# Attention and mixture of experts on eight cores: shared expert one group later, the first groups in an order by hand, x loads as steps with twelve places, weight casts in blocks, constants in two loads

## The chip, the cores and the metric

One Trainium2 chip, eight cores. Each core runs the same program on its own sequence of 2048 tokens (x is 8 x 2048 x 1024), with all weights read from memory; nothing is exchanged. A core has TensorE (PE, matrix products), VectorE (DVE), ScalarE (ACT), GpSimd (POOL) and SyncE (SP, which here only issues transfers), each running its own list of instructions in order and waiting on semaphores. Sixteen DMA engines move data for SP, ACT and POOL. The metric is the device time of the slowest core, in microseconds.

## The reference, cut to what matters

```
x = x + attention(layernorm(x))
x = x + ffn(layernorm(x))

attention(x):                      # retention, 16 heads of 64
  q, k, v = per-head products of x with wq, wk, wv
  scores  = (q k^T) * D            # D: causal decay, one gamma a head
  norm    = groupnorm(scores v) * gn_scale + gn_bias
  gate    = x w1
  return (silu(gate) + norm) w2

ffn(x):                            # 8 experts of 1024, the best 2 a token
  probs    = softmax(x router_w);  topw, topi = top_k(probs, 2)
  routed   = sum over the chosen experts e of topw * silu(x w1[e]) w2[e]
  shared   = silu(x gate_w) * (x up_w) down_w
  return routed + sigmoid(x shared_gate_w) * shared
```

## The kernel before

The 2048 tokens of a core are 16 tiles of 128, two tiles make a group of 256. All work is cut into named steps, and one list, ORDER, holds them. Each engine walks the whole list and emits its own part of each step, so the list sets the order on all engines at once. Semaphores carry the data dependences; a matrix product that finds its inputs unready holds all of PE.

For a tile `t` the steps are: `st1` (DVE: mean and variance; POOL: the power -0.5), `ln1` (ACT: normalise), `tr1` (PE: transpose; ACT: copy out). For a group `g`: `q` (PE, ACT). For a tile and half of the heads `h`: `v` and `sc` (PE: v and scores; DVE: scale and causal mask), `intra` (PE: scores by v plus state; ACT), `upd` (state). `gate` is the product with w1, 16 matrix products a step; `gnst` the group norm's statistics. Then a second part: `turn`, `bc` (DVE: norm, plus gate), `om` (the product with w2; DVE adds it to x in place), `st2`, `ln2` (x2 rows, which SP also stores to memory as x2rd), `tr2`, `rt` (router). `first` to `rows` choose the experts on DVE, `sct` scatters each token's number into lists in memory (POOL). The shared expert is `gu` (four steps a group, 32 matrix products each), `dn` and `dadd` (four each); `dadd` ends a tile, and SP stores it to the output. `cast` (POOL) converts an expert weight block from fp32 to bf16, memory to memory, for the expert part, 48 times 512 KB.

The list of the attention part is made by `attention_order`: stage `s` holds the first part of group `s` (t1), the second part of group `s-1` (t2), the choice of experts of `s-2` (r), the shared expert of `s-2` (b) and the statistics and transposes of group `s+1` (t0). The table AT gives every step a place in the stage as a fraction; steps are sorted by it. `turning_order` is written out and leads from attention to the experts: last second part, last choices, shared expert of groups 6 and 7, then `lists` (read the lists) and the gathers. Then come the experts, one after another, each `l1` (L712), `l2` (L728).

x is held in NX = 10 places (xr). `load_x(t)` for t of 10 or more first waits on SP until output tile t-10 is stored from the same place. It is called in step `st1` for tile t+2. SP issues in order: what stands behind such a wait waits too. The weights w1a, w2a, wgu, wdn and the first expert's are cast by POOL's DMAs straight into SBUF, in rows of 1024 elements (wgu: 2048). Ten small tables of constants are ten loads. Zero rows (zrow, 1280 KB) and empty lists (padm) are written to memory in step `setup`, right after the first tiles. The first 16384 bytes of each SBUF partition are kept for the descriptors of POOL's DMAs.

## Time and profile before

| | us |
|---|---|
| median of 3 runs | 738.39 |
| lowest, highest | 730.42, 746.17 |
| profiled execution, its own time | 735.96 |
| span of its slowest core | 734.4 |
| spans of the eight cores | 719.3 to 734.4 |
| PE busy on the slowest core | 660.1 (90%) |
| DVE, ACT, POOL busy | 326.3, 280.4, 240.7 |

The profile is of one execution, on the slowest core, core 5. The span runs from its first to its last instruction. A busy time is the sum over an engine's instructions; a matrix product that runs at half clock is busy for longer. "L712" is line 712 of the kernel, the one that issues the instruction; PE stands for matrix products, DVE, ACT and POOL for the other engines, SPq for a transfer that SP issues. P is PSUM.

### The profile page before, as it was taken

What the parts mean: (1) busy time and instruction counts of PE and PEld (TensorE: products, weight loads), DVE (VectorE), ACT (ScalarE), POOL (GpSimd) and SP (SyncE); (2) the same over time, 40 slices, a digit from 0 to 9 for tenths busy, and PEclk for the clock granted to TensorE, in tenths of its full rate; (3) what the DMA queues carried; (4) which work ended last, traced back from release to release, by engine and by line L of the source; (5) the groups of instructions that cost most, each with busy time, mean ns of one, the idle gap of its engine ahead of it and who ended that gap; (6) DMA issues with size and microseconds to landing.
All of it is one profiled execution on the core that took longest, in us unless ns stands there. A gap on an engine that the chain in (4) does not pass through costs nothing.

```text
span 734.4 us, 15912 instructions; the slowest of 8 cores (719.3 to 734.4 us)
## 1 busy us (share of the span) xinstructions
PE 660.1 (90%) x5736; PEld 446.3 (61%) x5736; DVE 326.3 (44%) x888; ACT 280.4 (38%) x482; POOL 240.7 (33%) x227
## 2 busy tenths in 40 slices
PE   2388799999899998599998898999999999999995
PEld 2265476675775865466766565757566665748462
DVE  3547657767767764665766763201010010214000
ACT  2364622733625425326314210333433333333332
POOL 1334401613523333223025034333424243431403
PEclk9898989999999999799999999999999999999998
DMA  8999999999999999999933926999999999997628
GB/s 192 224 214 155 165 173 115 133 136 138 155 150 131 132 146 147 136 105 102 167 48 98 191 59 186 310 265 282 258 296 194 286 240 261 241 257 170 94 37 133
DMA packets 48579, 127.14 MB, mean 173 GB/s; under 512 B 6880, under 2 KB 7264, under 8 KB 48496
## 3 DMA queue, kind: packets, MB, share of 16 engines
q0 software_dynamic: 30064, 68.22, 65.4%
q1 hardware_dynamic: 18000, 56.75, 24.7%
q10 hardware_dynamic: 432, 1.08, 0.6%
q8 instruction: 50, 0.82, 0.4%
q14 instruction: 33, 0.27, 0.1%
HBM read 132.96 MB, written 58.11 MB: 260 GB/s over the span
## 4 chain that ended last, share of the span: by engine, by line
PE 61%; DMA 21%; issue 5%; ACT 5%; DVE 4%; POOL 1%; SPq 1%; DVEq 0%; another core or an unknown queue 0%; POOLq 0%; ACTq 0%
PE P L712 17%; PE P L728 15%; DMA out<-xr 11%; DMA xr<-x 9%; PE P L676 7%; PE P L632 5%; PE P L517 4%; PE P L688 3%; PE P L699 2%; PE P L738 2%; DVE stt L778 1%; ACT x L1112 1%; ACT sq L1086 1%; PE P L547 1%; PE P L571 1%
## 5 line engine op out<-in xcount | busy, mean ns | idle before, releaser
L712 PE MATMUL P<-xst,ew 128*128 128x288 bf16 x1024 | 132.8, 286 | 1.9 <-DVE xst L1015 1.9
L676 PE MATMUL P<-x2T,wgu_sb 128*128 128x256 bf16 x1024 | 120.9, 278 | 3.2 <-DMA wgu_sb<-wgu 1.9
L712 PEld LDWEIGHTS P<-xst,ew 128*128 128x128 bf16 x1024 | 97.7, 98 | 28.4 <-issue 5.0
L676 PEld LDWEIGHTS P<-x2T,wgu_sb 128*128 128x128 bf16 x1024 | 100.0, 100 | 20.2 <-issue 5.8
L728 PE MATMUL P<-ew,hT 128*128 128x512 bf16 x512 | 111.8, 379 | 0.0
L1015 DVE COPY xst<-P 128x1024 bf16<-128x1024 bf16 (+1 forms) x40 | 25.3, 638 | 187.0 <-PE P L699 187.0
L1217 POOL TENSOR_TENSOR rstd<-gtmp,mhalf 128x16 bf16<-128x16 f32 x16 | 46.8, 2924 | 129.9 <-DVE gtmp L839 129.9
L1148 ACT ACTIVATE hT<-P 128x288 bf16<-128x288 f32 x128 | 51.5, 412 | 91.0 <-PE P L712 76.4
L728 PEld LDWEIGHTS P<-ew,hT 128*128 128x128 bf16 x512 | 50.0, 98 | 58.9
L1267 POOL DMA_INDIRECT out<-yb,meta x32 | 50.4, 1575 | 104.2 <-ACT yb L1159 104.2
L1159 ACT ACTIVATE yb<-P,meta 128x512 f32<-128x512 f32 x64 | 44.1, 689 | 69.1 <-PE P L728 69.1
L1187 POOL TENSOR_TENSOR mv<-mv,mhalf 128x1 f32<-128x1 f32 x32 | 17.8, 555 | 147.9 <-DVE mv L782 147.9
L517 PE MATMUL P<-xnt,w1a_sb 128*128 128x256 bf16 x512 | 64.6, 282 | 0.0
L688 PE MATMUL P<-wdn_sb,sgu 128*128 128x512 bf16 x256 | 61.6, 387 | 0.9 <-DVE sgu L983 0.9
L1251 POOL DMA_INDIRECT xs<-x2rd,meta x40 | 38.7, 967 | 66.8 <-PE P L699 53.7
L632 PE MATMUL P<-w2a_sb,gate 128*128 128x512 bf16 x256 | 57.8, 379 | 0.8 <-DVE gate L861 0.8
L1073 ACT ACTIVATE gate<-P 128x512 bf16<-128x512 f32 x32 | 19.1, 597 | 102.1 <-PE P L517 102.1
L517 PEld LDWEIGHTS P<-xnt,w1a_sb 128*128 128x128 bf16 x512 | 50.3, 101 | 9.6 <-issue 0.4
L778 DVE BATCH_NORM_STATS2 stt<-xr 128x6 f32<-128x512 f32 x64 | 41.0, 683 | 30.7 <-DMA xr<-x 30.5
L1141 ACT ACTIVATE sgs<-P 128x512 bf16<-128x512 f32 x32 | 19.0, 595 | 62.4 <-PE P L676 50.9
L632 PEld LDWEIGHTS P<-w2a_sb,gate 128*128 128x128 bf16 x256 | 24.0, 98 | 28.2 <-issue 1.2
L828 DVE TENSOR_TENSOR pb<-P,tri_sb 128x512 bf16<-128x512 f32 x64 | 41.1, 683 | 0.0
(137 smaller groups left out, 826.2 us busy)
## 6 DMA issues: line engine op xcount, KB each, us to landing
wbd<-we POOLq DMA_DIRECT2D x48, 512.0 KB, 77.5
ew<-wbd SPq DMA_DIRECT2D x12, 2048.0 KB, 26.4
xr<-x SPq DMA_DIRECT2D x16, 512.0 KB, 18.3
out<-xr SPq DMA_DIRECT2D x16, 512.0 KB, 19.1
stage<-wl SPq DMA_DIRECT2D x8, 1024.0 KB, 30.2
wgu_sb<-wgu POOLq DMA_DIRECT2D x1, 4096.0 KB, 66.9
x2rd<-x SPq DMA_DIRECT2D x16, 256.0 KB, 16.3
ew<-we POOLq DMA_DIRECT2D x2, 2048.0 KB, 21.6
```

What stands on the lines that cost most here:

```text
L517: mm = e.matmul(bank[:, GT * j:GT * j + GT], w1a[:, 1024 * k + 128 * mm_:1024 * k + 128 * mm_ + 128], xnt[g % 2][:, GT * k:GT * k + GT], s ...
L632: mm = e.matmul(bank[:, :], gate[g % 2][:, GT * k + 128 * i:GT * k + 128 * i + 128], w2a[:, 1024 * k + 512 * h:1024 * k + 512 * h + 512], ...
L676: mm = e.matmul(bank[:, GT * j:GT * j + GT], wgu[:, 2048 * k + col:2048 * k + col + 128], x2T[g % 2][:, GT * k:GT * k + GT], start=(k == 0 ...
L688: mm = e.matmul(bank[:, :], sgu[:, GT * k + 128 * i:GT * k + 128 * i + 128], wdn[:, 1024 * k + 512 * h:1024 * k + 512 * h + 512], start=(k ...
L712: mm = e.matmul(bank[:, 0:HC], ew[e_ % 3][:, 1024 * k + 128 * f_:1024 * k + 128 * f_ + 128], xst[e_ % 2][:, CAP * k + HC * c:CAP * k + HC ...
L728: mm = e.matmul(bank[:, :], hT[e_ % 2][:, CAP * k + 128 * i:CAP * k + 128 * i + 128], ew[e_ % 3][:, 8192 + 1024 * k + 512 * h:8192 + 1024 ...
L778: e.bn_stats(sv[:, 6 * h:6 * h + 6], xr[t % NX][:, 512 * h:512 * h + 512]).then_inc(s_bn, 1)
L828: e.tensor_tensor(dst[:, 512 * j:512 * j + 512].rearrange("p (s f) -> p s f", s=4), bank_of(*step, j=j)[:, :].rearrange("p (s f) -> p s f" ...
L1148: e.activation(hT[e_ % 2][:, CAP * f_ + HC * c:CAP * f_ + HC * c + HC], bank_of(*step)[:, 0:HC], AF.Silu).then_inc(empty(*step)[0], 1)
L1159: e.mul(yb[q % 4][:, 512 * h:512 * h + 512], bank_of(*step)[:, :], metaf[:, 2 * q + 1:2 * q + 2]).then_inc(empty(*step)[0], 1)
L1217: e.tensor_tensor(rstd[:, q:q + 16], gtmp[:, 16 * i:16 * i + 16], mhalf[:, 0:16], ALU.pow).then_inc(s_rs, 1)
L1267: e.indirect_dma_start(out=dout[:, :], out_offset=bass.IndirectOffsetOnAxis(ap=meta[:, 2 * q:2 * q + 1], axis=0), in_=yb[q % 4][:, :], in_ ...
```

## The change

1. `attention_order`: the first groups come from a new function `front_order`, a list written out by hand; the sorted stages begin at 2. The shared expert runs in stage s for group s-3 (was s-2), from stage 3 on. The fractions of AT are the same. `turning_order` now holds the shared expert of groups 5, 6 and 7.
2. x loads from tile 4 on are steps of their own, `xl`. NX is 12. Tiles 4 and 5 follow `setup`, tiles 6 to 9 stand in `front_order`, tiles 10 to 15 stand at 0.35 and 0.5 of stages 3, 4 and 5. A load of tile 6 to 11 waits until tile t-3 is normalised; from tile 12 on it waits for the output of tile t-12.
3. The space comes from `dynamic_dma_scratch_size=8192`: half of what was kept for POOL's descriptors.
4. w1a, w2a, wdn and the first expert's weights are laid out by the host as four blocks of 128 rows by 2048 elements and cast from these.
5. vtab, etab, tri, sel are one table `con`; stri, ones, rcon, gns, gnb are another, `con2`.
6. The zero rows and the empty lists are written in a new step `zero`, behind the loads of tiles 8 and 9; the wait for them moves from `tr2` of tile 0 to the load of tile 11.

```diff
-NX = 10
+NX = 12
...
+    "x": (0.35, 0.5),
...
+def front_order():
...
+    casts = [("cast", 1, w_, q) for w_ in range(2) for q in range(4)]
+    order = [st1(0), ln1(0), ("score",), tr1(0), st1(1), ln1(1), ("center",), tr1(1), ("setup",), ("xl", 4), ("xl", 5),
+             *[("q", 0, m) for m in range(4)], *att(0, 0), *att(0, 1), st1(2),
+             ("intra", 0, 0), ("upd", 0), *att(1, 0), ln1(2), ("intra", 0, 1), *att(1, 1), st1(3), casts[0],
+             gate(0, 0), ("gnst", 0), ("intra", 1, 0), ("upd", 1), gate(0, 1), ("intra", 1, 1), tr1(2), ln1(3),
+             gate(0, 2), ("xl", 6), ("xl", 7), tr1(3), ("gnst", 1), gate(0, 3), casts[1],
+             *[("q", 1, m) for m in range(4)], *att(2, 0), ("turn", 0), *att(2, 1), gate(1, 0),
+             ("intra", 2, 0), ("upd", 2), ("bc", 0, 0), ("bc", 0, 1), ("intra", 2, 1), st1(4), casts[2], ln1(4),
+             *att(3, 0), gate(1, 1), ("bc", 0, 2), ("gnst", 2), *att(3, 1), ("bc", 0, 3), st1(5), ln1(5),
+             ("intra", 3, 0), ("upd", 3), ("om", 0, 0), ("intra", 3, 1), ("om", 0, 1), tr1(4)]
+    order += [gate(1, 2), ("om", 1, 0), ("st2", 0), ("gnst", 3), ("om", 1, 1), ("ln2", 0), casts[3], ("st2", 1),
+              ("xl", 8), ("xl", 9), ("zero",), tr1(5), ("tr2", 0), ("ln2", 1), gate(1, 3), ("rt", 0), ("tr2", 1),
+              *casts[4:]]
+    return order, [("rt", 1)]
...
-            put(s, "b", [[("gu", s - 2, m)] for m in range(4)]
-                + [down_steps(s - 2, i, h) for i in range(2) for h in range(2)])
...
+        if s >= 3:
+            put(s, "b", [[("gu", s - 3, m)] for m in range(4)]
+                + [down_steps(s - 3, i, h) for i in range(2) for h in range(2)])
...
+            if 2 * s + 4 < NT:
+                put(s, "x", [[("xl", 2 * s + 4)], [("xl", 2 * s + 5)]])
...
-    nc = bass.Bass("TRN2", target_bir_lowering=False)
+    nc = bass.Bass("TRN2", target_bir_lowering=False, dynamic_dma_scratch_size=8192)
...
-        e.dma_start(out=w1a[:, :].rearrange("p (k f) -> p k f", k=8), in_=by_rows(dw1a[:, :])).then_inc(s_w1a, 16)
+        e.dma_start(out=quarters(w1a[:, :]), in_=by_quarters(dw1a[:, :, :])).then_inc(s_w1a, 16)
...
-            if t >= 4:
-                w.wait_ge(*empty("score", j=0))
-                w.wait_ge(*empty("score", j=1))
+            if t in (4, 5):
                 w.wait_ge(s_vbd, 2)
+            elif 6 <= t < NX:
+                w.wait_ge(s_xn, t - 3)
+            if t == NX - 1:
+                w.wait_ge(s_pre, 16)
+                w.wait_ge(s_pad, 16)
...
-        for to, of in ((vtab, dvtab), (tri, dtri), (etab, detab), (sel, dsel)):
-            e.dma_start(out=to[:, :], in_=of[:, :]).then_inc(s_con, 16)
+        e.dma_start(out=con[:, :], in_=dcon[:, :]).then_inc(s_con, 16)
...
-            if n == "setup":
+            if n == "zero":
...
-            elif n == "st1":
-                (t,) = a
-                if 4 <= t + 2 < NT:
-                    load_x(t + 2)
+            elif n == "xl":
+                load_x(*a)
```

How the instructions move, at three places. First DVE at the start, before, behind the centring of wv (BN_STATS on xr_127 and xr_128 are the statistics of tiles 2 and 3, the product into vt is `v`, the one into pb is `sc`):

```order
L807 TENSOR_SCALAR half_57<-half_57 128x8
L778 BN_STATS stt<-xr_127 128x6 x2
L780 BN_AGGR mv<-stt 128x2
L782 TENSOR_SCALAR mv<-mv 128x1
L778 BN_STATS stt<-xr_128 128x6 x2
...
L788 SCALAR_TENSOR_TENSOR mv<-mv 128x1 x2
L815 TENSOR_TENSOR vt_95<-P,vtab_sb 128x512
L828 TENSOR_TENSOR pb_97<-P,tri_sb 128x512 x2
```

The same place now (tile 2 is xr_120, tile 3 xr_121):

```order
L841 TENSOR_SCALAR half_55<-half_55 128x8
L849 TENSOR_TENSOR vt_90<-P,con_sb 128x512
L862 TENSOR_TENSOR pb_92<-P,con_sb 128x512 x2
L849 TENSOR_TENSOR vt_90<-P,con_sb 128x512
L862 TENSOR_TENSOR pb_93<-P,con_sb 128x512 x2
L812 BN_STATS stt<-xr_120 128x6 x2
...
L849 TENSOR_TENSOR vt_91<-P,con_sb 128x512
L862 TENSOR_TENSOR pb_94<-P,con_sb 128x512 x2
```

Tile 0's v and scores now come ahead of the statistics of tile 2, and tile 1's first half ahead of those of tile 3.

Second SP, before, from the loads of tiles 8 and 9 to those of tiles 10 and 11 (x_0 and x_1 are the x2 rows of an even and an odd tile, xr_125 and xr_126 the places of tiles 0 and 1):

```order
L1294 DMA xr_133<-x 128x1024
L1294 DMA xr_134<-x 128x1024
L1320 DMA x2rd<-x_0_113 128x1024
L1327 DMA out<-xr_125 128x1024
L1320 DMA x2rd<-x_1_114 128x1024
L1294 DMA xr_125<-x 128x1024
L1327 DMA out<-xr_126 128x1024
L1294 DMA xr_126<-x 128x1024
```

And now, from the same loads to those of tiles 12 and 13 (places xr_118 and xr_119):

```order
L1326 DMA xr_126<-x 128x1024
L1326 DMA xr_127<-x 128x1024
L1340 DMA x2rd<-zrow 128x5x1024
L1343 DMA metad<-padm 128x272
L1349 DMA x2rd<-x_1_107 128x1024
...
L1356 DMA out<-xr_118 128x1024
L1349 DMA x2rd<-x_1_107 128x1024
L1356 DMA out<-xr_119 128x1024
L1326 DMA xr_118<-x 128x1024
L1326 DMA xr_119<-x 128x1024
```

Both stores now stand ahead of both loads; the zero rows and empty lists stand ahead of the x2 rows of tile 1.

Third PE in the turn, before, from the transpose of tile 14 to the gathers (eye by x is `tr2`, rout is `rt`, wdn is `dn`, wgu is `gu`, eye by xs is the first expert's transpose):

```order
L642 MATMUL P<-eye_sb,x_0_113 128x128 x8
L653 MATMUL P<-rout_sb,x2T_122 128x9 x8
L642 MATMUL P<-eye_sb,x_1_114 128x128 x8
L688 MATMUL P<-wdn_sb,sgu 128x512 x8
L653 MATMUL P<-rout_sb,x2T_122 128x9 x8
L688 MATMUL P<-wdn_sb,sgu 128x512 x16
...
L688 MATMUL P<-wdn_sb,sgu 128x512 x8
L676 MATMUL P<-x2T_122,wgu_sb 128x256 x128
L688 MATMUL P<-wdn_sb,sgu 128x512 x32
L699 MATMUL P<-eye_sb,xs_147 128x128 x8
```

And now:

```order
L676 MATMUL P<-eye_sb,x_0_106 128x128 x8
L722 MATMUL P<-wdn_sb,sgu 128x512 x8
L687 MATMUL P<-rout_sb,x2T_115 128x9 x8
L676 MATMUL P<-eye_sb,x_1_107 128x128 x8
L722 MATMUL P<-wdn_sb,sgu 128x512 x8
...
L710 MATMUL P<-x2T_114,wgu_sb 128x256 x32
...
L710 MATMUL P<-x2T_114,wgu_sb 128x256 x96
L722 MATMUL P<-wdn_sb,sgu 128x512 x32
L710 MATMUL P<-x2T_115,wgu_sb 128x256 x128
L722 MATMUL P<-wdn_sb,sgu 128x512 x32
L733 MATMUL P<-eye_sb,xs_142 128x128 x8
```

A `dn` product now stands between a transpose and its router product, and one more group's shared work stands ahead of the first expert.

## Rows read from the trace of the kernel before

**Rows 1.** Cores side by side: span, mean granted clock of PE.
```profile
core 4: 723.6 us, clock 0.977
core 5: 734.4 us, clock 0.971
```

**Rows 2.** Page, DMA engines' busy share in tenths, 40 slices of 18.4 us.
```profile
DMA  8999999999999999999933926999999999997628
```

**Rows 3.** Stretches, core 5: length; busy of PE, PEld, DVE, ACT, POOL; clock, DMA share, GB/s.
```profile
22.30:35.50 13.20, 3.87 (x32) 2.55 (x33) 5.38 (x15) 3.44 (x6) 5.26 (x14) 0.77 1.14 236
35.50:82.46 46.96, 39.75 (x442) 27.07 (x443) 30.08 (x65) 25.39 (x41) 17.20 (x16) 0.88 1.01 179
...
211.12:259.04 47.92, 46.46 (x468) 33.13 (x469) 35.23 (x103) 22.27 (x36) 17.98 (x18) 1.00 1.02 136
259.04:319.42 60.38, 48.52 (x469) 33.90 (x470) 35.14 (x103) 22.15 (x36) 17.30 (x17) 0.92 1.04 140
...
393.88:458.10 64.22, 56.04 (x430) 38.29 (x431) 39.54 (x132) 10.25 (x17) 22.54 (x24) 0.97 0.60 131
458.10:734.40 276.30, 268.13 (x1960) 170.78 (x1960) 33.17 (x53) 100.65 (x200) 95.41 (x73) 0.99 0.90 221
```

**Rows 4.** Instructions in order of time: start, us; in brackets idle before, releaser.
```profile
35.50 1.01 PE L492 MATMUL P<-eye_sb,xn 128*128 128x128 bf16 x8 [9.33 <-ACT xn L1052]
...
298.53 1.29 DVE L778 BATCH_NORM_STATS2 stt<-xr 128x6 f32<-128x512 f32 x2 [13.28 <-DMA xr<-x]
...
300.65 0.59 PE L531 MATMUL P<-v_bd,xnt 128*128 128x128 bf16 x4 [9.21 <-DVE lg L872]
...
420.11 0.34 PE L653 MATMUL P<-rout_sb,x2T 128*128 128x9 bf16 x8 [1.35 <-ACT x2T L1123]
421.25 0.61 PE L642 MATMUL P<-eye_sb,x 128*128 128x128 bf16 x8 [0.80 <-ACT x L1112]
```

**Rows 5.** Transfers that SP issues, in order of time: start, us of issuing.
```profile
2.46 1.29 SPq L1300 DMA_DIRECT2D vtab_sb<-vtab  x1
...
5.67 1.58 SPq L1294 DMA_DIRECT2D xr<-x  x2
...
82.39 4.54 SPq L1320 DMA_DIRECT2D x2rd<-x  x2
...
254.96 1.34 SPq L1327 DMA_DIRECT2D out<-xr  x1
276.81 0.33 SPq L1294 DMA_DIRECT2D xr<-x  x1
```

**Rows 6.** Groups by line: busy us, mean ns | idle before.
```profile
L828 DVE TENSOR_TENSOR pb<-P,tri_sb 128x512 bf16<-128x512 f32 x64 | 41.1, 683 | 0.0
```

**Rows 7.** DMA issues: count, KB each, us from issue to landing.
```profile
wgu_sb<-wgu POOLq DMA_DIRECT2D x1, 4096.0 KB, 66.9
...
w1a_sb<-w1a POOLq DMA_DIRECT2D x1, 2048.0 KB, 30.0
...
x2rd<-zrow SPq DMA_DIRECT2D x1, 1280.0 KB, 19.6
...
metad<-padm SPq DMA_DIRECT2D x1, 136.0 KB, 20.7
```

**Rows 8.** One stage by line: L676, L688 (PE, PEld), L983, L992 (DVE).
```profile
211.12:259.04 47.92, 14.66 (x128) 12.21 (x128) 1.00 1.02 136
...
211.12:259.04 47.92, 7.59 (x32) 2.89 (x32) 1.00 1.02 136
...
211.12:259.04 47.92, 2.77 (x4) 1.00 1.02 136
...
211.12:259.04 47.92, 3.00 (x4) 1.00 1.02 136
```

**Rows 9.** Tile wbd: issue ns min/median/max, first and last start; landing us.
```profile
L1223 POOL DMA_DIRECT2D wbd<-we x48: 679/706/787, 34.1 to 334.8; - x48
...
DMA to landing us min/median/max: 50.4/77.5/102.1
```

162 lines of the change are left out of this document (86 added, 76 removed).

## The prediction

> **What bounds the kernel now.** I first looked at the cores side by side [rows 1]. The program ends when its slowest core ends: core 5 takes 734.4 us, core 4 only 723.6, with the same program. So I looked for what core 5 has more, and for what all have. Next the page's DMA line [rows 2]: the DMA engines are full until about slice 21 (385 us), so a transfer in that stretch is late by its queue, not by its size. Then I cut core 5 by stages [rows 3]. A steady stage takes 47.92 us with TensorE (PE) busy 46.46; the stage at 259.04 takes 60.38 with no more work. The first 13.20 us after the first projections hold 3.87 us of PE; the 46.96 after them hold 39.75 at a granted clock of 0.88; the turn from attention to experts, 64.22 us, holds 56.04. So outside the long stage PE bounds the kernel, with three leaks: the start, the turn, and on some cores x.
>
> The waits in order of time [rows 4] name the leaks. At 35.50 PE has stood 9.33 us: its next step is the transpose of tile 2, whose x has just landed. At 300.65 it has stood 9.21 us behind VectorE (DVE), which at 298.53 had waited 13.28 us for x of tile 15. In the turn it stands 1.35 and 0.80 us for ScalarE's copy between a tile's transpose and its router product, and for the layer norm before the next transpose.
>
> Why x is late is in SyncE's own order [rows 5]: the store of output tile 5 is issued at 254.96, then the load into its place must wait for it and goes out at 276.81, 21.9 us later; it lands 21.7 us after that, as 298.53 shows. Store and load are in one chain, and the second tile's store stands behind the first tile's load.
>
> **The change, part by part.** The sum is made on core 4, which has no such x stall in PE and so ends last once core 5's is gone; core 5 is then checked.
>
> *Twelve places, loads as steps.* A load now waits for the output of 12 tiles before instead of 10, and is issued after both stores of a pair, some 0.35 and 0.50 of a stage into the stage (the numbers of the diff), so about 0.6 and 0.53 of 47.92 us before its statistics: 29 and 25 us. The load took 21.7 us under full DMA. The chain store, load, store, load is gone; what is left of the wait for the second store is at most 21.9 - 0.36 x 48 = 5 us, on SyncE alone. So core 5's long stage falls by 60.38 - 47.92 = 12.5 us. On core 4: 0.
>
> *First groups by hand, constants in one load.* DVE no longer has the statistics of tiles 2 and 3 ahead of tile 0's masks, and PE no longer has tile 2's transpose ahead of tile 1's projections and scores. The four constant loads (issued from 2.46, before x of tile 2 at 5.67 [rows 5]) become one, so x of tiles 2 and 3 goes out some 2.5 us earlier in the same queue. What can now run in the hole is tile 0's and tile 1's masks on DVE, 8 halves of scores at 0.68 us [rows 6] and 4 v of the same width, 8.2 us. The first gate product still waits for w1a, which took 30.0 us from its issue near the start [rows 7]. So not the whole 9.33 us comes back: nothing if x still decides, all of it at best. I take 6, since the gates, which now follow the transpose at 35.50, could begin some 3 us before it, with some 3 us of scores and intra products done by then.
>
> *The stretch after it*, 46.96 us, has 7.2 us of PE idle and a clock of 0.88, which stretches 39.75 us of work by about 3 to 5. The new order puts a gate product between most dependent pairs. Gain between 0 and 10; I take 4, as groups 0 and 1 stay alone with each other.
>
> *Shared expert three groups behind.* This moves work, it removes none. From stage 2 go 14.66 + 7.59 = 22.25 us of PE and 2.77 + 3.00 = 5.8 us of DVE [rows 8]; both go to the turn. Stage 2 then holds 46.46 - 22.25 = 24.2 us of PE but 35.23 - 5.77 = 29.5 us of DVE, so **DVE becomes its bound**. Were it still bound by PE it would take 25.7 us. It takes at least 29.5, and at most 46 if DVE is busy only 64% of it, as in the stretch 35.50 to 82.46. The cost of the lag is therefore 3.8 to 20 us. I take 8: a stage of 34 us, DVE busy 87%, PE 71%, since three groups now run side by side and the later ones have no load to wait for.
>
> *The turn.* Its PE idle is 64.22 - 56.04 = 8.2 us. A `dn` product now stands between each transpose and router product: 1.35 + 0.80 us go, and with a whole group of shared work behind the lists the small waits near the gathers go too. Gain 2 to 8; I take 3, because the waits of the shared products for DVE stay.
>
> *Weight casts in blocks of 128 by 2048.* wgu already comes in 2048-element rows: 4096 KB in 66.9 us, 61 KB a us. w1a by 1024: 2048 KB in 30.0, 68 KB a us [rows 7]. So wider rows are not faster here. w1a at wgu's rate would land 3.5 us later, at best some us earlier. I take 0: the gates have w1a in time either way, and wgu is now first used in stage 3.
>
> A rule speaks against this part. These rates do not show how two queues share an engine. By the Trainium skill, "DMA: Bandwidth & Descriptors", Queues, rings and completion order, each DMA engine takes turns between queues a packet at a time; wider casts would then leave x fewer turns a microsecond. By that rule alone tiles 2 and 3 would land later and the 6 us of the start would be 0; it is a rival below.
>
> *The zero rows* (1280 KB) and the empty lists move from the start to after the loads of tiles 8 and 9. They took 19.6 and 20.7 us [rows 7]. Now x2 rows of tile 1 are stored behind them in one queue, ScalarE waits for that store before the layer norm of tile 3, and GpSimd waits for the lists before its first scatter. The first x2 rows went out at 82.39 [rows 5], now some 6 us sooner; the zero rows follow behind 1024 KB of x, each load 21.7 us at worst as above, so the store lands between 76 + 20 = 96 and 76 + 20 + 21.7 = 118 us. The layer norm is wanted near 76 + 34 = 110, a stage later. I take 0, bound 10.
>
> *Half the area for GpSimd's descriptors*: 0; its bound is the last rival.
>
> Sum on core 4: 723.6 - 6 - 4 + 8 - 3 = 718.6 us. On core 5: 734.4 - 12.5 - 5 = 717. The profiled time is 735.96 for a span of 734.4, so 1.6 lies around it: **720 us**. The profiled execution lies 2.4 us under the median of the three runs, 738.39; against that median 720 is 2.5% less. What this measurement can tell from no change is about 2%, 15 us: the line is at 723.6.
>
> **Rivals.**
> *DVE holds stage 2 to its old length.* For it: DVE is busy 73% of a full stage and 64% of the uncovered stretch, and the order within stage 2 was laid out with shared products as filler. Against: x waits for nothing there. Cost 20 instead of 8: 732, no change that can be told.
> *The front pays in full.* The hole gives 9, the stretch 8, the lag costs 5, the turn gives 6: 723.6 - 18 + 1.6 = 707.
> *Other traffic decides.* x of tiles 2 and 3 as late as now (6 us back; the packet rule would do this), or the zero rows hold ScalarE by up to 10: 726 to 730.
> *The loads stay late.* If 25 us do not suffice for a 21.7 us load behind a store, one core keeps most of its 12.5 us: 717 + 12 + 1.6 = 730. The full DMA line speaks for it, the margin of 3 us against.
> *Slower: GpSimd is held when it issues casts.* The casts took up to 102.1 us to land, 48 of them issued in 301 us, so up to 16 were under way at once; the longest issue was 0.79 us, so the old area held all of them [rows 9]. If half of it holds fewer than these 16, GpSimd stands in the issue until a cast lands, one each 6 to 7 us, eight a stage: a stage of 52 to 55 us instead of 47.92, and its powers for the layer norms late. Five stages: 20 to 36 us, 740 to 756. It decides from 16 casts; for it nothing but the halving, against it that the four weights are cut into half as many pieces. The size of that area by the Trainium skill ("SBUF — State Buffer", SBUF size: 192, 224, or 256?) is 16 KiB a partition, kept for the rings of software descriptors; how many casts that is no row shows.
>
> **Chances.** Forecast (713 to 727) 0.42; the front in full 0.16; DVE holds stage 2 0.14; other traffic 0.12; loads late 0.07; GpSimd held 0.09. Under 723.6 lie two thirds or more of the forecast (0.32) and the front in full (0.16): faster 0.48. Slower than 753 would be only part of the held case, but with other late surprises on eight cores I leave it 0.07. No change: 0.45. The range leaves out the held case and half of the best: 704 to 736.
>
> **What would show it.** Right: no PE wait of over 3 us after 40 us behind x on any core; spans of the cores within 5 us; first gate products before 35 us; stage 2 (the one without wgu products after the first router products) of 33 to 36 us, PE busy about 0.7 of it; stages 3 to 6 at 47.9; no wait of the router product on ScalarE's copy in the turn; the experts unchanged near 276.30 us [rows 3]. Wrong: a DVE wait on x over 5 us late in attention, a ScalarE wait on the store of x2 rows near 107, GpSimd issues of casts over 1 us, or stage 2 over 40 us. What moves the total most is stage 2 and which core is last.

## The result and the profile after

The changed kernel takes 751.74 us (median of 4 runs, 748.02 to 754.0), the kernel before 739.2 in the runs beside them. The ratio is 1.020 with a 95% interval of 1.015 to 1.026: **slower by 2.0%**, where 720 us was forecast. The interval excludes no change; whether the loss is over or under 2% it does not tell. In some executions the cores of one die run at a lower clock and the time is some per cent longer; ratios and intervals leave these out. The profiled execution took 751.34 us. Its spans, against [rows 1]:

```profile
core 3: 738.4 us, clock 0.968
...
core 6: 732.1 us, clock 0.972
core 7: 749.8 us, clock 0.960
```

The core that was slowest before, core 5 with 734.4, has 738.6 now, and core 3 went from 719.3 to 738.4. Lines of this part are from the profile of the changed kernel, where the same code stands some 34 lines lower than before: L676 is the transpose of x2, L710 and L722 the shared expert's products, L1146 ScalarE's second layer norm.

The first table of numbers to look at is not one of the profile's but is made from it: when PE starts certain steps (with the first weight load, up to 0.3 us ahead of the first product), taken as the mean over the eight cores, and the differences. "To tile 0" ends at the transpose of x2 of tile 0; the stretch "0 to 2" is what the prediction calls stage 2; "12 to experts" is the turn, from the transpose of tile 12 to the first expert product. All in us.

| kernel | to tile 0 | 0 to 2 | 2 to 4 | 4 to 12 | 12 to experts | experts | mean span | slowest |
|---|---|---|---|---|---|---|---|---|
| before | 81.4 | 49.1 | 48.4 | 196.7 | 71.0 | 277.8 | 724.4 | 734.4 |
| changed | 81.9 | 38.6 | 51.9 | 192.5 | 96.9 | 279.2 | 741.0 | 749.8 |
| difference | +0.5 | -10.5 | +3.5 | -4.2 | +25.9 | +1.4 | +16.6 | +15.4 |

The front gained nothing, stage 2 gained 10.5, the stage after it lost 3.5, the stages with the x loads gained 4.2 in the mean (9 on core 5, whose long stage is 50.4 us for 60.4), the turn lost 25.9 and the experts 1.4. That is the whole result. The same by windows on core 3, a core without a large disturbance in either profile. First the kernel before (start and end of the window, us, then busy us and number of instructions of PE, PEld, DVE, ACT and POOL, the granted TensorE clock, DMA share, GB/s): from the first projection to the transpose of tile 0, stage 2, the next, and the turn.

```profile
22.11:81.15 59.04, 43.65 (x475) 29.70 (x476) 35.43 (x79) 28.85 (x46) 22.44 (x30) 0.86 1.07 196
81.15:128.50 47.35, 44.97 (x459) 32.21 (x460) 33.21 (x98) 22.73 (x37) 13.43 (x14) 1.00 1.03 150
128.50:176.40 47.90, 46.44 (x469) 33.11 (x468) 35.15 (x103) 22.27 (x36) 18.00 (x18) 1.00 1.03 147
368.70:441.20 72.50, 60.80 (x488) 42.52 (x488) 42.98 (x142) 14.74 (x23) 25.20 (x26) 0.98 0.85 148
```

And the changed kernel, the same four and the experts:

```profile
24.78:81.93 57.15, 42.83 (x483) 29.80 (x483) 35.16 (x79) 29.99 (x49) 18.71 (x23) 0.91 1.04 184
81.93:120.31 38.38, 30.45 (x300) 19.48 (x301) 28.89 (x92) 18.48 (x29) 17.02 (x22) 0.82 1.02 167
120.31:174.00 53.69, 48.51 (x459) 33.98 (x460) 34.29 (x102) 23.10 (x37) 17.98 (x18) 0.90 1.00 130
364.50:459.47 94.97, 81.68 (x647) 57.92 (x647) 48.88 (x150) 17.16 (x27) 24.90 (x26) 0.98 0.66 125
459.47:738.40 278.93, 269.86 (x1960) 171.41 (x1960) 33.69 (x53) 100.98 (x200) 95.23 (x73) 0.98 0.92 219
```

Read the PE column with its count. Stage 2 lost 159 of the profile's 459 PE entries, but only 14.5 us of 44.97 busy, and 9.0 us of 47.35 of time. What is left runs at a mean clock of 0.82, with 8 us of idle PE. The turn got the same 159 (647 for 488), with 20.9 us more busy PE, and took 22.5 longer. The experts are as they were on this core; on core 2 they take 285.4 us, where no core of the kernel before took over 279.5.

The waits of the changed kernel on core 3 (start, us, engine, line, operation; in brackets the idle time before it and what ended it):

```profile
44.59 0.61 PE L526 MATMUL P<-eye_sb,xn 128*128 128x128 bf16 x8 [1.23 <-ACT xn L1086]
...
61.18 0.26 PE L581 MATMUL P<-qt,xnt 64*128 64x128 bf16 x1 [3.48 <-DVE pb L862]
...
81.93 0.61 PE L676 MATMUL P<-eye_sb,x 128*128 128x128 bf16 x8 [2.75 <-ACT x L1146]
...
86.06 0.61 PE L676 MATMUL P<-eye_sb,x 128*128 128x128 bf16 x8 [1.59 <-ACT x L1146]
...
128.74 1.01 PE L676 MATMUL P<-eye_sb,x 128*128 128x128 bf16 x8 [4.18 <-ACT x L1146]
...
418.56 1.65 PE L710 MATMUL P<-x2T,wgu_sb 128*128 128x256 bf16 x7 [5.22 <-DVE xr L1026]
```

Against [rows 4]: the wait of 8 to 9 us ahead of tile 2's transpose is gone (1.23 us now, at 44.59), and in its place stand waits of 3.48, 2.34 (at 67.01), 2.75 and 1.59 us, none of them on x. From the first projection to the transpose of tile 0, PE is idle 14.3 us (57.15 less 42.83) for 15.4 (59.04 less 43.65): the idle time has moved more than it has gone. The wait at 128.74 and that at 418.56 are new. The first of the two comes from ScalarE, and ScalarE's own row says why, with SyncE's issues beside it:

```profile
127.35 1.24 ACT L1146 ACTIVATE x<-xr,mv 128x1024 bf16<-128x1024 f32 x1 [4.10 <-DMA x2rd<-x]
```

```profile
82.17 1.30 SPq L1326 DMA_DIRECT2D xr<-x  x2
83.55 0.47 SPq L1340 DMA_DIRECT2D x2rd<-zrow  x1
84.12 0.65 SPq L1343 DMA_DIRECT2D metad<-padm  x1
85.88 2.67 SPq L1349 DMA_DIRECT2D x2rd<-x  x1
```

The layer norm of tile 3 waits until the x2 rows of tile 1 have left its buffer, and their store, issued at 85.88, stands behind two x loads and the zero rows. The zero rows took twice as long to land as in [rows 7] (38.9 for 19.6 us), and the weights of the shared expert less (50.9 for 66.9; in the kernel before it was 60.2 on core 3 itself), as the DMA issues of core 3 show:

```profile
wgu_sb<-wgu POOLq DMA_DIRECT2D x1, 4096.0 KB, 50.9
...
x2rd<-zrow SPq DMA_DIRECT2D x1, 1280.0 KB, 38.9
```

### The profile page after: what moved, and what is told of

It is laid out like the page before. It is cut to its first block, busy times and chain, and to the rows that moved or that the text cites. A ratio compares the mean times of both kernels' runs of the same rounds, so it can differ in the third digit from the quotient of the medians.

```text
span 749.8 us, 15918 instructions; the slowest of 8 cores (732.1 to 749.8 us)
## 1 busy us (share of the span) xinstructions
PE 667.8 (89%) x5736; PEld 450.4 (60%) x5736; DVE 326.8 (44%) x888; ACT 281.2 (38%) x482; POOL 240.0 (32%) x227
## 3 DMA queue, kind: packets, MB, share of 16 engines
q1 hardware_dynamic: 16992, 56.75, 26.3%
## 4 chain that ended last, share of the span: by engine, by line
PE 74%; DMA 8%; issue 5%; ACT 5%; DVE 5%; another core or an unknown queue 1%; POOL 1%; DVEq 0%; SPq 0%; POOLq 0%; ACTq 0%
PE P L746 17%; PE P L762 15%; PE P L710 14%; PE P L722 6%; PE P L666 6%; DMA x2rd<-x 5%; PE P L551 5%; DMA xr<-x 2%; PE P L733 2%; PE P L772 2%; DVE stt L812 1%; PE P L581 1%; ACT x2T L1154 1%; PE P L655 1%
## 5 line engine op out<-in xcount | busy, mean ns | idle before, releaser
L746 PE MATMUL P<-xst,ew 128*128 128x288 bf16 x1024 | 134.4, 288 | 2.5 <-DVE xst L1049 2.5
L710 PE MATMUL P<-x2T,wgu_sb 128*128 128x256 bf16 x1024 | 121.2, 279 | 6.4 <-DVE xr L1026 6.2
L710 PEld LDWEIGHTS P<-x2T,wgu_sb 128*128 128x128 bf16 x1024 | 100.4, 100 | 23.8 <-issue 8.8
L762 PEld LDWEIGHTS P<-ew,hT 128*128 128x128 bf16 x512 | 50.1, 98 | 58.8
L722 PE MATMUL P<-wdn_sb,sgu 128*128 128x512 bf16 x256 | 60.9, 386 | 2.6 <-DVE sgu L1017 2.6
L666 PE MATMUL P<-w2a_sb,gate 128*128 128x512 bf16 x256 | 59.8, 387 | 2.7 <-DVE gate L895 2.7
L812 DVE BATCH_NORM_STATS2 stt<-xr 128x6 f32<-128x512 f32 x64 | 41.0, 682 | 11.3 <-DMA xr<-x 11.1
L1017 DVE TENSOR_TENSOR sgu<-P,sgs 128x512 bf16<-128x512 f32 x32 | 22.1, 691 | 45.3 <-PE P L710 34.0
## 6 DMA issues: line engine op xcount, KB each, us to landing
out<-xr SPq DMA_DIRECT2D x16, 512.0 KB, 18.4
```

Of the source, the lines that this page charges most:

```text
L666: mm = e.matmul(bank[:, :], gate[g % 2][:, GT * k + 128 * i:GT * k + 128 * i + 128], w2a[:, 1024 * k + 512 * h:1024 * k + 512 * h + 512], ...
L710: mm = e.matmul(bank[:, GT * j:GT * j + GT], wgu[:, 2048 * k + col:2048 * k + col + 128], x2T[g % 2][:, GT * k:GT * k + GT], start=(k == 0 ...
L722: mm = e.matmul(bank[:, :], sgu[:, GT * k + 128 * i:GT * k + 128 * i + 128], wdn[:, 1024 * k + 512 * h:1024 * k + 512 * h + 512], start=(k ...
L746: mm = e.matmul(bank[:, 0:HC], ew[e_ % 3][:, 1024 * k + 128 * f_:1024 * k + 128 * f_ + 128], xst[e_ % 2][:, CAP * k + HC * c:CAP * k + HC ...
L762: mm = e.matmul(bank[:, :], hT[e_ % 2][:, CAP * k + 128 * i:CAP * k + 128 * i + 128], ew[e_ % 3][:, 8192 + 1024 * k + 512 * h:8192 + 1024 ...
L812: e.bn_stats(sv[:, 6 * h:6 * h + 6], xr[t % NX][:, 512 * h:512 * h + 512]).then_inc(s_bn, 1)
```

## The experiments

Theory A: the lag of the shared expert is what costs. Stage 2 was bound by PE with the shared products as filling; without them it is held by other steps, at a lower clock, and falls far less than the work that left, while the turn, PE-bound already, takes all of it. Smaller terms beside it: the zero rows, an add behind the routing chain, wide weight packets. Theory B: the hand order of the first groups, or other traffic, costs. Each kernel was profiled and timed against the kernel before on its chip. In the same measure as above:

| kernel | to tile 0 | 0 to 2 | 2 to 4 | 4 to 12 | 12 to experts | experts | mean span | median us, ratio [95%] |
|---|---|---|---|---|---|---|---|---|
| e1_lag2 | 81.2 | 50.0 | 48.0 | 192.4 | 71.7 | 281.2 | 724.5 | 730.9, 0.986 [0.982, 0.991] |
| e5_x | 81.2 | 49.6 | 47.9 | 193.2 | 71.9 | 279.8 | 723.7 | 733.9, 0.990 [0.985, 0.994] |
| e2_lag3 | 82.1 | 38.6 | 47.5 | 198.7 | 98.2 | 279.7 | 744.8 | 754.3 (744.4 to 758.2), no interval |
| e3_rows | 83.5 | 39.3 | 47.4 | 192.7 | 96.3 | 278.8 | 738.0 | 748.1, 1.010 [1.006, 1.015] |
| e4_zero | 82.1 | 38.7 | 47.6 | 193.7 | 96.8 | 278.6 | 737.5 | 748.9, 1.017 [1.008, 1.025] |
| e7_dve | 81.5 | 40.3 | 50.3 | 195.2 | 96.0 | 278.8 | 742.2 | 750.6, 1.018 [1.009, 1.027] |
| e8_dadd | 81.2 | 38.7 | 50.4 | 194.8 | 88.9 | 279.6 | 733.5 | 747.6, 1.013 [1.003, 1.024] |
| e9_planned | 82.7 | 49.3 | 48.0 | 192.6 | 70.8 | 280.0 | 723.3 | 733.6, 0.994 [0.989, 0.998] |
| e10_fill | 79.9 | 38.7 | 48.7 | 194.5 | 97.3 | 279.4 | 738.6 | 745.8, 1.009 [1.004, 1.015] |
| e11_best | 80.4 | 48.4 | 48.7 | 195.1 | 72.4 | 278.8 | 723.7 | 734.2, 0.995 [0.990, 1.000] |
| e12_planned | 81.0 | 49.5 | 48.2 | 193.4 | 73.5 | 279.2 | 724.8 | 732.4, 0.993 [0.989, 0.997] |
| e13_tidy | 81.0 | 38.6 | 47.5 | 192.0 | 93.8 | 282.6 | 735.5 | 744.9, 1.002 [0.998, 1.005] |

A stretch of one profile is sharper than the total: stretches 0 to 2 and 2 to 4 repeat within 0.3 us where nothing disturbs them (0 to 2 is 38.6 to 38.7 us in six kernels with the lag of three), while the slowest of eight cores moves by several us from run to run.

### The lag undone in the changed kernel

```
-        if s >= 3:
-            put(s, "b", [[("gu", s - 3, m)] for m in range(4)]
-                + [down_steps(s - 3, i, h) for i in range(2) for h in range(2)])
+        put(s, "b", [[("gu", s - 2, m)] for m in range(4)]
+            + [down_steps(s - 2, i, h) for i in range(2) for h in range(2)])
...
```

The turning order is again that of the kernel before.

> The changed kernel with the shared expert two groups behind again, its turn in the old order; all else as changed. Theory A (the lag costs what it uncovers): with three groups behind, stage 2 (from the transpose of tile 0 to that of tile 2) fell only from 54.1 to 50.9 us, VectorE being in the way, and the turn grew by 22.3 us. With two behind stage 2 is 53 to 55 us again, the turn 65 to 68, and the slowest core ends 17 to 21 us before the changed kernel's: 729 to 735 us. Theory B (the hand order of the first groups or other traffic is what costs): the turn shrinks, but the stretch to tile 2 or the steady stages stay longer than in the kernel before, and the whole stays above 742 us.

The figures for stage 2 in that text don't reach to the transpose of tile 2 as it says. On core 3 the 54.1 us run from the transpose of tile 0 to the router product of tile 3; the 50.9 us of the changed kernel run on to its first shared product, at 132.81, and to the router product of tile 3 it is 49.2. Its turn begins at the router product of tile 12. In the measure of the table stage 2 was 47.4 and is 38.4 on that core. The same holds for the figures expected of e2_lag3.

Measured: 730.9 us, ratio 0.986 [0.982, 0.991]; the mean span falls by 16.5 us, the slowest core by 19.2. The turn is 71.7 for 96.9. Core 3, stage 2, the next and the turn:

```profile
82.20:131.10 48.90, 45.68 (x451) 32.67 (x452) 33.12 (x99) 21.62 (x34) 17.00 (x22) 0.97 1.00 156
131.10:179.10 48.00, 46.54 (x470) 33.12 (x469) 35.40 (x104) 22.32 (x36) 18.00 (x18) 1.00 0.99 147
374.50:445.60 71.10, 60.90 (x487) 41.98 (x487) 43.15 (x142) 14.75 (x23) 24.90 (x26) 0.98 0.73 142
```

PE is busy 45.68 of 48.90 us again, at a clock of 0.97. By the measure of the expectation stage 2 is 55.7 us on core 3 and the turn 67.1. Theory A holds for what the lag costs, theory B falls: with everything else of the change in place the kernel is faster than the one before. The gain is that of the slowest core (730.6 for 734.4); the mean span is the same (724.5 for 724.4).

What makes core 0 the last here lies in the experts, 285.0 us on it and 279 to 280 on five of the others. VectorE waits for a part of a late expert's weights, its copy for the next product stands behind that, and PE waits for the copy; the same comes again at 671, and by then core 0 is some 7 us behind core 2:

```profile
663.04 1.29 DVE L1058 CAST ew<-stage 128x1024 bf16<-128x1024 f32 x2 [7.13 <-DMA stage<-wl]
```

```profile
665.08 1.14 PE L745 MATMUL P<-xst,ew 128*128 128x288 bf16 x8 [2.54 <-DVE xst L1048]
```

Core 2 of the changed kernel and cores 2 and 4 of e13_tidy have such a wait (3.10, 6.22 and 6.51 us) between 674 and 690 us; no core of the kernel before has one of over 1.5 us there. Why these loads are late was not tried.

### Twelve places and x steps alone, then the lag on top

```
-NX = 10
+NX = 12
...
+        if s >= 2 and 2 * s + 4 < NT:
+            put(s, "x", [[("xl", 2 * s + 4)], [("xl", 2 * s + 5)]])
```

The descriptor area is 8192 here too, since the two places need the room.

> The kernel before with twelve places for x, with loads as steps of their own from tile 8 on, and with the descriptor area of 8192; nothing else. Theory A: the wait of 13 us for x on the slow cores goes, each steady stage takes 47.9 us on all cores, and the slowest core comes to what the others had: 722 to 728 us of span, where the kernel before has 734 to 739. Theory B (the transfer is late by its queue, whatever place it has): a stage over 55 us stays on some core, and the time is within 4 us of the kernel before.

Measured: ratio 0.990 [0.985, 0.994]. In the kernel before, VectorE waited for x between 90 and 400 us on every core, from 2.6 us in all on core 4 to 15.9 on core 5; here no core has such a wait, nor has the changed kernel. The slowest core came to 729.5 us, a little above the range given: the long stretch of another core now has a different cause. On core 2 PE stands in tile 14's stage, with nothing in the profile that it waits for:

```profile
312.54 0.29 PE L552 MATMUL P<-qt,xnt 64*128 64x128 bf16 x1 [4.71 <-issue]
```

Such waits fall on other cores in every profile (0 to 11 us on a core between 90 and 400 us), also in the kernel before.

> The one before it with the shared expert three groups behind, stages and turn as in the changed kernel; start, casts and constants as before. Theory A: 17 to 21 us more than with two groups behind, with stage 2 at 50 to 52 us and the turn at 87 to 90. Theory B (the lag is free, and the hand order or the traffic costs): less than 6 us more.

The edit is the changed kernel's lag and its turning order, put on the kernel e5_x. Measured: 744.8 for 723.7 in the mean, +21.1, at the upper edge of theory A. Stage 2 gives 11.1 and the stage after it 0.4; the turn takes 26.3; the stages from tile 4 on take 5.5, about half of it in waits without a named cause. The other pair that differs in the lag, the changed kernel and e1_lag2, shows nothing there (192.5 and 192.4), so these 5.5 us are not shown to be the lag's. The lag costs 16 us or more in this kernel too, which has none of the hand order.

### Casts by rows

```
-        e.dma_start(out=quarters(w1a[:, :]), in_=by_quarters(dw1a[:, :, :])).then_inc(s_w1a, 16)
+        e.dma_start(out=w1a[:, :].rearrange("p (k f) -> p k f", k=8), in_=by_rows(dw1a[:, :])).then_inc(s_w1a, 16)
...
```

The other four weights alike.

> The changed kernel with every weight cast by rows of 1024 again in place of blocks of 2048. Theory A (wide packets of the first projection's weights delay the small loads beside them): the weights for the score matrix and x of tile 1 land 1.4 and 2.7 us earlier, the first projections begin 2 to 3 us earlier, and the whole is 2 to 3 us shorter. Theory B (the start is late for its new order, not for the packets): both times as in the changed kernel, within 1 us, and so the whole.

Measured: the first projection starts at 21.4 us in the mean for 23.7, as theory A has it, but the transpose of tile 0 comes at 83.5 for 81.9. On core 4 the transpose of tile 1 and the first gate product:

```profile
18.63 1.01 PE L526 MATMUL P<-eye_sb,xn 128*128 128x128 bf16 x8 [4.48 <-ACT xn L1086]
...
34.68 1.65 PE L551 MATMUL P<-xnt,w1a_sb 128*128 128x256 bf16 x7 [5.18 <-DMA w1a_sb<-w1a]
```

and in the changed kernel, the same transpose on the same core:

```profile
22.12 1.01 PE L526 MATMUL P<-eye_sb,xn 128*128 128x128 bf16 x8 [7.45 <-ACT xn L1086]
```

So blocks cost x of tile 1 3.5 us and give w1a 5.2 us (27.6 for 32.8 from issue to landing), and the hand order, whose gates start at 31 to 34 us, needs w1a more. The trade is even to slightly good; of what was expected, the earlier projections came true and the shorter front did not. By the Trainium skill, "DMA: Bandwidth & Descriptors", SWDGE vs HWDGE vs iDMA, a DMA engine goes round-robin between its queues and switches only at packet boundaries. The trace agrees: x of tile 1 pays those 3.5 us, and in the first 30 us of core 4 GpSimd's queue moved 2.10 MB in 825 packets with the blocks, 1.94 MB in 945 with the rows.

The mean span is still 3.0 us shorter, because the pause at 128.74 is missing here: the zero rows land in 33.7 us for 38.9 on core 3, early enough.

### The zero rows earlier

```
-             gate(0, 2), ("xl", 6), ("xl", 7), tr1(3), ...
+             gate(0, 2), ("xl", 6), ("xl", 7), ("zero",), tr1(3), ...
...
-              ("xl", 8), ("xl", 9), ("zero",), tr1(5), ...
+              ("xl", 8), ("xl", 9), tr1(5), ...
```

> The changed kernel with the zero rows and the blank row numbers written some 30 us earlier (after the loads of tiles 6 and 7, not after those of 8 and 9), so that they are ahead of no store of x2 rows. Theory A: the 38.9 us from their issue to their landing held back the store of tile 1, ScalarE's next write to that buffer and TensorE's transpose of tile 3 (4.2 us on core 3 at 128.74), after which TensorE's clock stood lower; the stretch from the transpose of tile 2 to that of tile 4 falls from 53 to 47.4 us on the six cores that have it, and the slowest core ends 4 to 6 us earlier. Theory B (the pause has another cause, or the stretch is bound by VectorE): it stays within 1 us of 53, and the whole too.

Measured: the stretch 2 to 4 takes 47.4 to 48.0 us on all eight cores, where six had 52.7 to 53.7. The mean span falls by 3.4 us, the slowest core by 6.6, a little over the 4 to 6 expected; between the medians (748.9 and 751.7) the intervals do not tell a difference. On core 3 the stretch is

```profile
119.50:167.00 47.50, 46.08 (x459) 32.76 (x460) 34.09 (x102) 22.81 (x37) 17.99 (x18) 0.96 1.02 134
```

against 53.69 us with 48.51 busy at a clock of 0.90. Of the 6.2 us, 4.2 were the pause, and PE was busy 2.4 us longer with the same products at the lower clock after it. Theory A holds.

### More work for VectorE in stages 2 and 4

```
+            if n in ("choose", "choose2", "count", "weights", "weights2", "ranks", "places", "rows") and a[0] in (0, 2):
+                w.wait_ge(s_con, 16)
+                w.wait_ge(s_dm, more[0])
+                e.tensor_reduce(dmy[:, :], con[:, 0:512].rearrange("p (t c) -> p t c", t=8), AXX, ALU.max).then_inc(
+                    s_dm, 1)
+                more[0] += 1
```

> The changed kernel with eight more reductions of VectorE (128x512 f32 to 128x8, an estimated 0.6 us each, 5 us in all) in the routing steps of group 0, which run in stage 2, and as many in those of group 2, in stage 4. They compute nothing that is used. Theory A (without the shared expert's products stage 2 is bound by VectorE): the stretch from the transpose of tile 0 to that of tile 2 grows by 4 to 5 us from 38.4, while the later one, where TensorE is the bound, stays at 47.9. Theory B (stage 2 is bound by the chain of dependent steps or by TensorE, as before): neither grows by over 1.5 us.

The added operations, by line (number, ns, first and last start):

```profile
L806 DVE TENSOR_REDUCE dmy<-con_sb x16: 674/679/686, 91.3 to 221.0; 128x8 f32<-128x512 f32 x16
```

Seven of the eight of group 0 stand, on core 3, ahead of VectorE's last step for the layer norm that the transpose of tile 2 waits for (it starts at 119.56): 4.8 us of work. Over all cores the stretch grew by 1.8 us (40.3 for 38.6). In stage 4, where PE is the bound and all 5.4 us lie inside, it grew by 0.5 us in the mean (49.1 for the changed kernel's 48.6). So the sign of theory A is right and its size is not: the stretch grew by some 40% of the work added, less than the 4 to 5 us of theory A and a little more than the 1.5 us of theory B. VectorE is one part of what holds stage 2, and not its one bound.

### The adds of the turn ahead of the routing chain

```
-  f7, c7, d7, ("dn", 5, 1, 0), ("dn", 5, 1, 1), gu6[0], w7, n7, ("dadd", 5, 1, 0), gu6[1], k7, p7, o7, v7, *s7,
-  ("lists",), ("dadd", 5, 1, 1), gu6[2], gu6[3]
+  ("dn", 5, 1, 0), f7, c7, d7, ("dn", 5, 1, 1), ("dadd", 5, 1, 0), gu6[0], w7, n7, ("dadd", 5, 1, 1), gu6[1],
+  k7, p7, gu6[2], o7, v7, *s7, gu6[3], ("lists",)
```

> The changed kernel with the last adds of group 5's shared expert and the last products of group 6's moved ahead of routing steps in VectorE's order in the turn. Theory A: TensorE's wait of 5.2 us behind VectorE's add at 418.56 goes, the turn is 3 to 5 us shorter, and the slowest core ends as much earlier. Theory B (the routing chain then ends as much later, and the experts wait for it): the wait goes, but the first expert product starts within 1 us of where it did.

Measured: the turn takes 88.9 for 96.9 us, more than the wait of 5.2 us and more than the 3 to 5 expected; the mean span falls by 7.4 us. On core 0:

```profile
358.20:446.20 88.00, 78.93 (x641) 57.21 (x646) 48.66 (x150) 17.12 (x27) 24.75 (x26) 1.00 0.76 139
```

The PE order did not change, only that of VectorE's adds and shared steps against its routing steps. Theory A, and more than it: PE stood behind an add that stood behind VectorE's routing steps. Against the kernel before, the turn is now 17.9 us longer with 22.25 us more PE work in it.

### Hand order against the table

The changed kernel with the table of the kernel before for all groups, two groups behind, zero rows in the setup step (so the place of the zero rows changes with the order).

> The changed kernel with the steps of all groups placed by the table again, as in the kernel before (shared expert two groups behind, zero rows in the setup step), so that of the change the constants in two loads, the block casts, the x steps and the twelve places are left. Against the one with two groups behind and the hand order (730.9 us, ratio 0.986) it shows the hand order alone. Theory A (the hand order only trades the wait for tile 2 for seven smaller ones and holds the stretch from the transpose of tile 0 to that of tile 2 at 49 to 50.6 us): the transpose of tile 0 comes at 80 to 82 us as there, the stretch after it takes 47.4 to 48.5, and the whole is 2 to 4 us shorter, 726 to 730. Theory B (the hand order saves time): 733 or more.

Measured: 723.3 for 724.5 us in the mean of the spans, medians of 733.6 and 730.9 with intervals that overlap. The median is theory B's figure and the mean points the other way: no difference between the two orders can be told. The stretch 0 to 2 is 47.4 us on two cores, 48.7 on one and 50.1 to 50.3 on five, with no wait to set them apart. The clock does. Core 0, then core 1, each from 4 and 8 us after its transpose of tile 0:

```profile
86.40:90.40 4.00, 2.98 (x37) 2.10 (x36) 2.57 (x11) 3.37 (x9) 3.73 (x3) 0.71 1.03 195
90.40:94.40 4.00, 4.00 (x21) 2.81 (x21) 2.73 (x9) 3.00 (x4) 3.11 (x5) 0.50 1.03 187
```

```profile
83.80:87.80 4.00, 3.05 (x43) 2.27 (x42) 2.50 (x10) 3.35 (x9) 3.59 (x3) 1.00 1.06 222
87.80:91.80 4.00, 4.00 (x46) 3.36 (x44) 3.51 (x12) 3.54 (x5) 3.22 (x5) 1.00 1.03 186
```

The same steps, at nearly the same busy share ahead of them; one core falls to half clock (1.2 GHz) and gets through 21 PE entries in 4 us, the other stays at 2.4 GHz and gets through 46. The stretches of the cores differ by the 2.8 us or so that this costs. The kernel before has the same split: 47.4 to 47.5 us on cores 0 to 3, 50.2 and more on cores 4 to 7.

### Unused products in the waits

```
+MORE = {("gnst", 0): 8, ("tr1", 3): 4, ("v", 3, 0): 7, ("om", 0, 0): 9, ("tr2", 0): 10, ("tr2", 1): 6, ("rt", 0): 4, ...}
...
+            if step in MORE:
...
+                w.wait_ge(*bank_free(*step))
...
+                for _ in range(MORE[step]):
+                    e.matmul(bank[:, 0:512], a_bd[:, 0:128], a_bd[:, 0:512], start=True, stop=True, ...)
```

> The kernel e4_zero with products of the same two tiles, 128x512 each and never used, put into the bank of nine steps ahead of their work, 61 in all, where TensorE waits in the first groups and in stage 2 (13.4 us of work at full clock, for waits of 1.1 to 3.5 us each). Theory A (the pauses let TensorE's clock fall to half, and the work after them then takes twice as long; this is much of what the hand order and the lag lost): the granted clock from 54 to 95 us goes from 0.5 to 0.7 in the low stretches to near 1.00, the transpose of tile 0 comes at 77 to 79 us in place of 82.1, and the stretch from there to tile 2's takes 34 to 36.5 in place of 38.7. Theory B (both are bound by the chain of VectorE's and ScalarE's steps): the clock rises and neither stretch changes by over 1 us. Theory C (the added products cost as work): both grow by 2 us or more.

Measured, against e4_zero: the transpose of tile 0 comes at 79.9 for 82.1, stage 2 stays at 38.7. Core 3 from 54 to 66 us, and the whole of stage 2:

```profile
54.00:58.00 4.00, 2.53 (x30) 1.80 (x27) 2.94 (x8) 0.83 (x1) 1.26 (x2) 1.00 1.09 197
58.00:62.00 4.00, 2.29 (x39) 1.59 (x40) 4.00 (x10) 0.90 (x2) 1.22 (x1) 0.71 0.97 158
62.00:66.00 4.00, 4.00 (x11) 1.44 (x11) 3.56 (x9) 0.00 (x0) 1.78 (x2) 0.50 1.03 170
79.40:117.80 38.40, 33.70 (x324) 20.49 (x325) 28.86 (x92) 18.59 (x29) 17.12 (x22) 0.91 1.03 158
```

Stage 2 took 38.4 us on core 3 at a clock of 0.82 (the changed kernel), 38.6 at 0.87 (e4_zero) and 38.4 at 0.91 (here): theory B there. Nor did it grow by the added products, so PE's work does not hold it either. In the front the filling gave 2.2 us of the 3 to 5 expected, and half clock still came at 60 us. The clock is a term of the front, and not what sets stage 2.

> The changed kernel with the shared expert two groups behind (as e1_lag2), the early zero rows (as e4_zero), and 48 such unused products in the waits of the hand order. Theory A (clock): the transpose of tile 0 comes at 77 to 79 us, the stretch to tile 2's takes 47.4 to 48 in place of 49.9, and the slowest core comes to 722 to 726 us. Theory B: within 2 us of e1_lag2's 730.9.

Measured: stage 2 with two groups behind is 48.3 to 48.4 us on all eight cores for 49.0 to 50.6, the transpose of tile 0 at 80.4 for 81.2, the mean span 723.7 for 724.5. The median, 734.2 us, ratio 0.995, is not better than e1_lag2's and 3 us above it, so neither theory has the total: what the clock gives back up to tile 2, some 2 us, drowns in the spread of the slowest core.

> The kernel e9_planned (733.6) with 48 such products in the waits of the table's order, 22 of them ahead of the transpose of tile 2, where TensorE stands 6.6 to 9 us for x. Theory A (clock): no stretch at half clock from 30 to 39 and from 54 to 63 us, the transpose of tile 0 at 78 to 80 us in place of 82.7, the stretch after it 47.4 on every core in place of 47.4 or 50.3, and the slowest core at 722 to 728 us. Theory B: within 2 us of e9_planned.

Measured: on six cores the transpose of tile 0 comes at 76.3 to 79.0 us for 79.8 to 83.2 (and 88.9 on one), but on two at 90, and three cores that are early then wait for the shared expert's weights in stage 2 (3.78, 2.15 and 5.72 us, stretches of 52.8, 50.9 and 55.5). The mean span is 724.8 for 723.3. Half of the early cores run into the next transfer: theory B by the total; of theory A only the earlier transpose of tile 0 came true, on six cores.

### Both repairs with the lag kept

> The changed kernel with both repairs: the zero rows early (e4_zero) and the adds ahead in the turn (e8_dadd), the shared expert still three groups behind. Theory A (the two are separate terms, and what is left is the lag itself: some 11 us saved in stage 2, some 17 added in the turn): stage 2 at 38.7, the next at 47.6, the turn from the transpose of tile 12 at 88 to 90 us, so the cores' mean span some 8 us under e4_zero's 737.5, 728 to 732, and 4 to 7 above the 724.4 of two groups behind. Theory B (the order of the turn only moves a wait): the turn is above 93 us again.

Measured: ratio 1.002 [0.998, 1.005], so the two repairs take back the whole loss in the time of the slowest core. The mean span, 735.5 us, is 11 above the kernel before and above two groups behind, where 4 to 7 were expected. Stage 2 and the next are as expected (38.6 and 47.5). The turn, 93.8 in the mean, is not: 88 to 91 us on cores 0, 1, 4 and 5, 95 on core 6 and 99 to 100 on cores 2, 3 and 7. On core 2 PE waits for the rows of the first expert:

```profile
453.12 0.69 PE L733 MATMUL P<-eye_sb,xs 128*128 128x128 bf16 x5 [10.88 <-DMA xs<-x2rd,meta]
```

That gather needs the lists, and the lists need the last scatters to have landed. GpSimd issued the last of these at 416.78, as early as in e8_dadd (419.1 on the same core), so VectorE's routing chain is not what is late. SyncE's next load of the lists then waited for them until 440.42 (the line gives us in total, times, longest):

```profile
416.78 0.95 POOL L1261 DMA_INDIRECT metad<-ext,pos  x1 [0.30 <-issue]
```

```profile
SPq L45 <- DMA metad<-ext,pos: 34.0, 1, 34.0
```

The DMA engines of this core are still full between 420 and 430 us, where in e8_dadd they are almost idle. First e13_tidy, then e8_dadd, core 2:

```profile
420.00:430.00 10.00, 10.00 (x93) 8.90 (x91) 2.13 (x3) 1.79 (x3) 0.00 (x0) 1.00 0.97 99
```

```profile
420.00:430.00 10.00, 10.00 (x83) 7.83 (x81) 2.51 (x5) 1.19 (x2) 0.01 (x1) 1.00 0.12 21
```

So the scatters are late with the transfers around them, and the two repairs don't simply add up. Why the engines stay full so much longer than in e8_dadd is open.

## Why the prediction was wrong

The forecast put the slowest span at 718.6 us (core 4's 723.6 less 5), and it was 749.8, 31.2 us more. In the prediction's own terms, each measured as the mean over the cores:

| term | forecast | measured | missed by |
|---|---|---|---|
| start and stretch | -6 and -4 | +0.5 | 10.5 |
| lag: 22.25 us of work less the gain of stage 2 | +8 | +11.7 | 3.7 |
| the turn beyond that work | -3 | +3.7 | 6.7 |
| zero rows (stretch 2 to 4) | 0 | +3.5 | 3.5 |
| x places (tiles 4 to 12) | 0 on core 4 | -4.2 | -4.2 |
| experts | 0 | +1.4 | 1.4 |
| slowest core against the mean | -0.8 (core 4) | +8.8 | 9.6 |

The x places count 0 on core 4, where PE had no such stall, and shorten the mean. Set against the kernel before, the loss is the lag's: lag and turn together cost 15.4 of the 16.6 us of mean span, and e1_lag2 takes 16.5 back. Set against the forecast, no single step failed alone; by size they are the front, the level of the slowest core, the turn, and then the lag's own term:

- **Start and stretch, -6 and -4: the largest miss, both came to nothing.** The step was that what runs in the hole, and a gate product between most dependent pairs, would shorten the front. The wait for tile 2 did go, and the first gates came at 30.9 to 33.8 us (34.2 to 36.3 before). But the transpose of tile 0 came at 81.9 for 81.4 us: the first projections began 2.2 us later behind the wide casts (e3_rows), and of PE's 15.4 idle us on core 3 14.3 are still there, as waits of 1.2 to 3.5 us. e9_planned against e1_lag2 shows the hand order worth nothing that can be told. The packet rule's rival had x right, 28.1 us for 27.0 at tile 2 on core 3 and 19.7 in e3_rows; but tile 2's transpose now comes at 44.59, so x is not what lost the 6 us.
- **The lag, +8 us: under-sized, and VectorE as the bound of stage 2 right only in part.** The step was "I take 8: a stage of 34 us", bound by VectorE busy 87% of it. Stage 2 takes 38.6 (49.1 before, so -10.5 and not -14), with VectorE busy 75% of it on core 3, and PE busy 30.45 us and not 24.2, as its clock fell to 0.82. That makes 11.7, inside the bounds of 3.8 to 20. Why 38.6: not the clock (e10_fill, 0), not PE's work, and VectorE's only in part (e7_dve, 1.8 us for 4.8 us added). What is left to hold it is the order of dependent steps that pass from engine to engine; that is argued, not shown.
- **The turn, -3 us: wrong in sign.** Gains were looked for in the waits of the old turn, and the 1.35 and 0.80 us at tiles 14 and 15 did go (the 1.35 us at tile 13, which the change leaves as it was, stayed). The order in which the added work made a new wait was not looked at: `dadd` of group 5 behind the routing steps of group 7 on VectorE, with `gu` of group 6 waiting for its bank behind it. It cost 8 us (e8_dadd); without it the turn gains 4.3 us on its work, which is what the prediction had looked for. The prediction had walked PE's queue there and not VectorE's.
- **Zero rows, 0 with a bound of 10: on the path.** The wait named under "wrong", ScalarE on the store of x2 rows, is there, at 127 and not at 107: 3.4 us in the mean on the total (e4_zero). The error was to take the 19.6 us of [rows 7], measured at the start, for a place behind two x loads at 83.55 us, where they took 38.9.
- **x places, 12.5 us on the worst core: the mechanism right.** No core waits for x any more (e5_x); the long stage of core 5 is 10 us shorter in the changed kernel. The slowest core falls by 4.9 us in e5_x, and the gain stays: it is most of what e1_lag2 has over the kernel before.
- **The slowest core, forecast at core 4's level.** The spans were to lie within 5 us; they spread over 17.7. Of the two last cores, core 7 comes to the transpose of tile 0 2.2 us late and takes 101.3 us for the turn, and core 2 loses 6 us in the experts, 3.10 of them behind VectorE at 690 us. On others PE's waits without a named cause add up to 4 us between 90 and 400 us. The prediction gave no reason why nothing but x should set the cores apart.
- **Block casts, 0:** w1a 5 us sooner, x of tile 1 3.5 later, about even. **Half the descriptor area, 0:** right; GpSimd issues its casts in 679 to 792 ns as in [rows 9], and the rival of the held casts falls. **Experts, 0:** right on seven cores.

No rival had it. "DVE holds stage 2 to its old length", 732 us, named the right place, but stage 2 did not keep its length, and it had no loss in the turn. "GpSimd is held", 740 to 756, covers the measured time by a mechanism that did not happen. No case joined a smaller gain in the front with a loss in the turn, and so 750 was outside the range.

**Left open**: the waits without a named cause, the late weights in the experts, and which chain of steps sets 38.6 us.

The lowest ratio of the study is e1_lag2's, the change with the shared expert two groups behind: 0.986 of the kernel before, where the changed kernel is at 1.020. e5_x, which has of the change only the x steps and places, is at 0.990, and the intervals overlap.
